# Local-attention layers of a fused transformer kernel: one block for all turns, batched Gelus, waits for weights at their first use

## What was changed

All turns and the block ahead of them now stand in one block, with semaphores that count through. A class lays out the jobs of each turn. In the turns with attention:

- The gate and value of a block of 128 hidden columns are one job, `up`; ScalarE copies its 512 columns of PSUM to SBUF. The six Gelus run one after the other behind the last exponentials of the turn (slot 5), in place, and VectorE multiplies all six in slot 6. The down projection of both tiles is one job in slot 7.
- The ups start in slot -1 instead of 1. The q, k, v of the next item are in slots 8 and 9, with five banks of PSUM instead of two.
- The last tile of an item is shifted and normalised at the end of its own turn instead of at the start of the next; its transposes are the first thing of the next turn.
- Weights are waited for where they are used. The first load of q, k and v is cut in three, each with its own semaphore; rotary tables and head scales are loaded from ScalarE's queue; the tables of layer 1 are made in the first turn with attention.
- The value and gate parts that are 42 rows high are multiplied at 42 rows, and no memset of their padding is left.

```diff
 QK_RING = 4
-FFN_STEPS = (1, 2, 3, 4, 5, 5)
-DOWN_STEP = 6
+TAIL_BANKS = [0, 1, 2, 6, 7]
+FFN_STEPS = (-1, 0, 1, 2, 3, 4)
+WO_STEP, GELU_STEP, DOWN_STEP = 5, 5, 7
+NORM_STEP, TABLE_STEP = 7, 4
...
+class Turn:
+
+
+    def __init__(self, i):
+        self.cur, self.prev, self.ahead = (n if 0 <= n < ITEMS else None for n in (i, i - 1, i + 1))
+        self.attend = self.cur is not None
+        self.last = PAIRS + 1
+        self.slots = range(-2, self.last + 1) if self.attend else [-2]
+        self.jobs = {s: [] for s in self.slots}
+        self.u0 = PAIRS * max(0, i)
+        self.r0 = QK_RING * (i + 1)
+        cur, prev, ahead = self.cur, self.prev, self.ahead
+        if prev is not None:
+            self.at(-2, ("hT", 0, prev))
+            for f in range(FT):
+                self.at(FFN_STEPS[f], ("up", f, prev))
+        if self.attend:
+            self.at(WO_STEP, ("wo", first_tile(cur), cur))
+        if prev is not None:
+            self.at(DOWN_STEP, ("down", 0, prev))
+        if ahead is None:
+            if self.attend:
+                self.at(self.last, ("wo", first_tile(cur) + 1, cur))
+            return
+        t0, t1 = tiles(ahead)
+        q, k, v, qT, kT = ([(w, t, ahead) for t in (t0, t1)] for w in ("q", "k", "v", "qT", "kT"))
+        zT = ("zT", 0, ahead)
+        if not self.attend:
+            self.at(-2, zT, q[0], k[0], v[0], q[1], k[1], v[1], qT[0], kT[0], qT[1], kT[1])
+        elif prev is None:
+            self.at(-1, zT, q[0])
+            for s, job in enumerate((k[0], q[1], k[1], v[0])):
+                self.at(s, job)
+            self.at(4, v[1], qT[0], kT[0])
+            self.at(5, qT[1], kT[1])
+            self.at(self.last, ("wo", first_tile(cur) + 1, cur))
+        else:
+            self.at(DOWN_STEP, zT)
+            self.at(self.last - 1, q[0], k[0])
+            self.at(self.last, q[1], ("wo", first_tile(cur) + 1, cur), k[1], v[0], v[1], qT[0], kT[0], qT[1], kT[1])
+
+    def at(self, slot, *some):
+        self.jobs[slot if self.attend else -2] += some
+
+    def banks(self, slot):
+
+        if self.attend and (slot < self.last - 1 or self.prev is None or self.ahead is None):
+            return JOB_BANKS
+        return TAIL_BANKS if self.prev is not None else list(range(8))
+
+    def held(self, s):
+
+        if not self.attend or s not in self.jobs or s == self.last:
+            return []
+        keys = [job for job in self.jobs[s] if job[0] in "qk"]
+        return keys[1:] if s == self.last - 1 else keys
+
+    def taken(self, s):
+
+        return self.held(s - 1) + [job for job in self.jobs[s] if job not in self.held(s)]
+
+
+def layer(item):
+    return item // HALVES
+
+
+def first_tile(item):
...
-        with nc.Block(no_gpsimd_drain=True) as block:
-            @block.gpsimd
...
-        ph.clear()
...
+        all_loaded = [(loaded[l], 16 * len(parts[l])) for l in range(L)]
+
+        turns = [Turn(i) for i in range(-1, ITEMS + 1)]
+        order, bank_of, prior, last_in, placed = [], {}, {}, {}, Counter()
+        for n, slot, job in job_order(turns):
+            tn = turns[n]
+            banks = tn.banks(slot)
+            bank = banks[placed[tuple(banks)] % len(banks)]
+            placed[tuple(banks)] += 1
+            bank_of[job], prior[job] = ps[:, bank, :], last_in.get(bank)
+            last_in[bank] = job
+            order.append(job)
+        number = {job: i for i, job in enumerate(order)}
+        by_act = ("v", "qT", "kT", "up")
...
-        def turn(cur, prev, ahead):
...
-            with nc.Block(no_gpsimd_drain=True) as block:
...
+        with nc.Block(no_gpsimd_drain=True) as block:
+            @block.sync
+            def _(sp):
+                for i in range(3):
+                    cols = slice(i * INNER, (i + 1) * INNER)
+                    sp.dma_start(wqkv[:, 0, :, cols], a["L0_ffn_wqkv"][0].rearrange("(t p) n -> p t n", p=P)[:, :, cols]) \
+                      .then_inc(qkv_in[i], 16)
...
+                def bias(item):
+
+                    pool.wait_ge(hn_done, HW * (item + 1))
+                    pool.wait_ge(*shifted_by(item, 1))
+                    pool.wait_ge(*all_loaded[layer(item)])
+                    mine = slice(first_tile(item), first_tile(item) + HW)
+                    dst = stream(item)[:, mine, :]
+                    if layer(item) == L - 1:
+                        nc.gpsimd.tensor_tensor(dst, dst, z[:, mine, :], ALU.add).then_inc(summed_z, 1)
+                        pool.wait_ge(summed_z, item - (L - 1) * HALVES + 1)
+                    nc.gpsimd.tensor_tensor(dst, dst, b2[:, layer(item), :].unsqueeze(1).to_broadcast([P, HW, C]),
...
+                def gelu(item, f):
+                    rows = up_rows(f)
+                    act.wait_ge(*out_of(("up", f, item)))
+                    nc.scalar.activation(up[0:rows, f, 1, :], up[0:rows, f, 1, :], ACT.Gelu,
+                                         bias=b1[0:rows, layer(item), 1, f:f + 1]).then_inc(gelu_done, 1)
...
+                act.dma_start(raw[:].rearrange("p a b t d -> p (a b) t d"),
+                              a["rotary"].rearrange("a b (t p) d -> p (a b) t d", p=P)).then_inc(tables, 16)
+                for l in range(L):
+                    for i, n in enumerate("qk"):
+                        act.dma_start(head_scale[:, l, i, :], a[f"L0_ffn_{n}_scale"][l][None, :]
+                                      .to_broadcast([P, LD])).then_inc(tables, 16)
+                for tn in turns:
+                    if tn.prev is not None:
+                        act.wait_ge(*all_loaded[layer(tn.prev)])
+                    for s in tn.slots:
+                        if tn.attend and s >= -1:
+                            if s == -1:
+                                exps(tn, 0)
+                            if s + 2 < PAIRS:
+                                exps(tn, s + 2)
+                            if 0 <= s < PAIRS:
+                                take_probT(tn, s)
+                        for job in tn.taken(s):
+                            take(tn, job)
+                        if tn.attend and tn.prev is not None and s == GELU_STEP:
+                            for f in range(FT):
+                                gelu(tn.prev, f)
...
+                def hidden(item):
+                    dve.wait_ge(*all_loaded[layer(item)])
+                    for f in range(FT):
+                        rows = up_rows(f)
+                        dve.wait_ge(gelu_done, FT * item + f + 1)
+                        nc.vector.scalar_tensor_tensor(
+                            out=up[0:rows, f, 0, :], in0=up[0:rows, f, 0, :], scalar=b1[0:rows, layer(item), 0, f:f + 1],
+                            in1=up[0:rows, f, 1, :], op0=ALU.add, op1=ALU.mult).then_inc(hid_done, 1)
+
...
+                for tn in turns:
+                    for s in tn.slots:
+                        if tn.attend and s >= -1:
+                            if s == -1:
+                                maxima(tn, 0)
+                            if s + 2 < PAIRS:
+                                maxima(tn, s + 2)
+                            if s + 1 < PAIRS:
+                                divide(tn, s + 1)
+                            if s >= 2:
+                                take_outputs(tn, s - 2)
+                            if any(unit(tn, job) % QK_RING == QK_RING - 1 for job in tn.held(s - 2)):
+                                scale(tn.r0 + QK_RING - 1)
+                            if s == NORM_STEP:
+                                norm(tn.cur, 0)
+                            if s == NORM_STEP + 1:
+                                normed(tn.cur, 0)
+                            if s == GELU_STEP + 1 and tn.prev is not None:
+                                hidden(tn.prev)
+                        for job in tn.taken(s):
+                            if job[0] == "down" and not tn.attend:
+                                hidden(tn.prev)
+                            take(tn, job)
+                            if job[0] == "zT" and not tn.attend:
+                                nc.vector.memset(kz[:, LH // 2 + 1:], 0.0)
+                                make_tables(0)
+                        if tn.attend and tn.prev is None and s == TABLE_STEP:
+                            make_tables(1)
+                        if tn.attend and s == tn.last:
+                            norm(tn.cur, 1)
+                        if s == tn.slots[-1] and any(unit(tn, job) % QK_RING == QK_RING - 1
+                                                     for job in tn.jobs[s] if job[0] in "qk"):
+                            scale(tn.r0 + QK_RING - 1)
+                        if tn.attend and s == tn.last:
+                            normed(tn.cur, 1)
...
+                def score(tn, u):
+                    w, h = window(tn, u)
+                    c0, n = first_col(tn, u), tn.u0 + u
+                    if u == 0:
+                        pe.wait_ge(*out_of(("kT", tiles(tn.cur)[1], tn.cur)))
```

(107 more changed lines are left out.)

638 lines of the change are left out of this document (295 added, 343 removed).

## The computation

```python
def _layer(x, wqkv, qs, ksc, wo, lg, lb, w1, b1, w2, b2):
    h = shift_token(x)                      # right half of the columns taken from the token before
    q, k, v = jnp.split(h @ wqkv, 3, axis=-1)          # 8 heads of 64
    q, k = rotary_xpos(l2norm(q) * qs, l2norm(k) * ksc)
    o = local_attention(q, k, v)            # windows of 128, each looks at itself and the one before
    x = x + o @ wo
    h = shift_token(x)
    h = (h - mu) / jnp.sqrt(var + 1e-05) * lg + lb     # mu, var over the columns
    a, g = jnp.split(h @ w1 + b1, 2, axis=-1)          # 682 columns each
    return x + (a * gelu(g)) @ w2 + b2
```

## The kernel as it stood

| | |
|---|---|
| time, median of 3 runs | 1014.11 us (1010.78 to 1014.37) |
| profiled execution: its own time | 1018.21 us |
| profiled execution: span of its slowest core | 1016.6 us |
| PE busy | 777.1 us (76%) |
| VectorE (DVE) busy | 456.5 us (45%) |
| ScalarE (ACT) busy | 439.9 us (43%) |
| GpSimd (POOL) busy | 175.7 us (17%) |
| local layers, from the first weight load to the first instruction of the next phase | 354.8 to 699.4 us of the span |
| table loads of ScalarE at the exponentials' line | 16, 20.5 us |

### Profiler output for the unedited kernel

The page is one execution under the profiler, slowest core; times in us unless marked ns, Lnnn a source line. Parts: engine busy times, 40 slices in busy tenths (PEclk is TensorE's granted clock), DMA queues, the critical chain, the costliest instruction groups (busy, mean ns, idle before and its releaser), DMA issues. The chain is left out here.

```text
span 1016.6 us, 15812 instructions; the slowest of 8 cores (998.9 to 1016.6 us)
## 1 busy us (share of the span) xinstructions
PE 777.1 (76%) x4615; PEld 382.5 (38%) x4615; DVE 456.5 (45%) x784; ACT 439.9 (43%) x894; POOL 175.7 (17%) x241
## 2 busy tenths in 40 slices
PE   4538687699999872867776778756448998997998
PEld 3313232122222441344444434445111222235898
DVE  2236576577730152524253254223488887103411
ACT  1502244467688422325525435511005776881121
POOL 3411022122121032400050051011100010112200
PEclk7856787899999985878998997979656999997899
DMA  6668512811000075000000000004790034504200
GB/s 131 140 118 124 88 32 62 109 50 37 28 15 12 2 196 172 1 3 4 3 1 3 4 1 3 3 4 67 133 131 18 4 24 159 180 12 116 72 1 12
DMA packets 65984, 57.82 MB, mean 57 GB/s; under 512 B 26513, under 2 KB 56846, under 8 KB 65902
## 3 DMA queue, kind: packets, MB, share of 16 engines
q1 hardware_dynamic: 65902, 56.80, 27.5%
HBM read 45.19 MB, written 8.41 MB: 53 GB/s over the span
## 5 line engine op out<-in xcount | busy, mean ns | idle before, releaser
L773 DVE TENSOR_REDUCE first_mx<-first_ps 128x2 f32<-128x1024 f32 (+4 forms) x136 | 144.2, 1096 | 70.9 <-PE first_ps L834 38.9
L748 ACT ACTIVATE first_prob<-first_ps 128x512 f32<-128x512 f32 (+4 forms) x272 | 136.6, 562 | 84.8 <-PE first_ps L860 43.8
L773 DVE TENSOR_REDUCE last_mx<-last_ps 128x2 f32<-128x1024 f32 (+1 forms) x104 | 117.1, 1179 | 32.8 <-PE last_ps L834 32.6
L748 ACT ACTIVATE last_prob<-last_ps 128x512 f32<-128x512 f32 (+1 forms) x208 | 112.0, 599 | 39.9 <-PE last_ps L857 39.1
L1690 PE MATMUL local_ps<-local_hnT,local_w 128*128 128x256 f32 (+1 forms) x192 | 51.9, 423 | 26.2 <-ACT local_gel L1446 25.4
L857 PE MATMUL last_ps<-last_late_qpack,last_late_kpack 112*128 112x512 bf16 (+1 forms) x208 | 67.7, 400 | 3.1 <-DMA last_late_qpack<-last_m_rows 2.5
L857 PE MATMUL first_ps<-first_cross_qpack,first_cross_kpack 112*128 112x512 bf16 (+1 forms) x208 | 66.7, 392 | 2.0 <-ACT first_prob L748 1.8
L834 PE MATMUL last_ps<-last_late_kpack,last_late_qpack 48*128 48x512 bf16 (+1 forms) x256 | 45.0, 406 | 21.4 <-DVE last_mx L773 19.0
L834 PE MATMUL first_ps<-first_cross_kpack,first_cross_qpack 48*128 48x512 bf16 (+1 forms) x256 | 39.6, 358 | 27.9 <-DVE first_mx L773 12.3
L872 PE MATMUL last_ps<-last_prob,all_late_vals 128*17 128x256 f32 (+3 forms) x560 | 59.8, 500 | 1.1 <-ACT last_sums L735 0.9
L1672 PE MATMUL local_ps<-local_wqkv,local_hT 128*128 128x512 f32 x96 | 50.9, 670 | 12.3 <-DVE local_by_cos L1520 7.0
(11 more groups left out here) (305 smaller groups left out, 1199.9 us busy)
## 6 DMA issues: line engine op xcount, KB each, us to landing
tail_w<-in_L_ffn_W SPq DMA_DIRECT2D x8, 1024.0 KB, 9.2
first_cross_kpack<-cross_kspill SPq DMA_DIRECT2D x24, 200.1 KB, 10.3
last_late_kpack<-late_kspill SPq DMA_DIRECT2D x24, 200.1 KB, 11.2
moe_w<-in_L_ffn_W SPq DMA_DIRECT2D x8, 512.0 KB, 7.9
local_wqkv<-in_L_ffn_wqkv SPq DMA_DIRECT2D x2, 1536.0 KB, 8.5
local_w<-in_L_ffn_w SPq DMA_DIRECT2D x2, 1364.0 KB
late_kspill<-first_beside_parts SPq DMA_DIRECT2D x6, 300.8 KB, 5.0
first_rden<-first_den_spill SPq DMA_DIRECT2D x28, 64.0 KB, 2.2
```

The source lines that it names most:

```text
L748: nc.scalar.activation(prob[0:rows, i % PROBS, q0:T], ps[0:rows, SCORE_BANK + i % S2_RING, q0:T], ACT.Exp, scale=SCALE).then_inc(exp_done, 1)
L773: nc.vector.tensor_reduce(out, src, AX_X, ALU.max).then_inc(jobs.taken["dve"], 1)
```

## Expected

No engine is full; chains between engines and meetings bound the local layers. Start 4 us, weights' wait 9, three feed-forward turns 27: 40 us, less 2 for the last turn, 38, so 976 us, range 960 to 993.

## On the chip

Run time went down by 3.6%.

| | before | after |
|---|---|---|
| time, median | 1014.24 us | 976.45 us |
| profiled execution: its own time | 1018.21 us | 977.02 us |
| its span, slowest core | 1016.6 us | 975.4 us |

The ratio of the times is 0.9636, with a 95% interval of 0.9597 to 0.9676: the kernel is faster by 37.8 us. The forecast was 976 us. The ratios leave out three executions, of three kernels, in which the cores of one die had a lower clock and the time was some per cent longer. The slowest core had the same granted TensorE clock in both profiled executions, 0.859, so the clock does not explain the gain.

A forecast was written before the change was run, and what follows sets the result against it.

The forecast's parts named there:

- The start, 4 + 9 us: Start of the local layers: cut load and no first meeting give 4 us; no wait for both layers' weights, about 9.
- the other side: Slower kernel: unfenced loads delay rotary tables, queued Gelus stall weights and down projection, 8 us a turn, about 1021 us; chance 0.03.
- the likeliest case: Whole kernel: gains of 40 us less 2 us for the last turn, so 976 us; chance of faster 0.93.
- Slots near 4.7 us, 6 us a turn: Five slots of feed-forward turns: without table swaps PE's order sets the slot, 4.7 instead of 5.92 us, 6 us a turn.
- Ups moved to the start of the turn, 3 us a turn: First 10 us of feed-forward turns: PE works 6.31 us, so up matmuls placed there gain some 3 us.
- Meeting and last tile's norm, 2.5 us a turn: Feed-forward turns: without the meeting and the late norm of the last tile, 2.5 us more gained a turn.
- Given back by the six Gelus in a row, 2.5 us a turn: Feed-forward turns: one table load and six Gelus before pair 6's transposed weights expose some 2.5 us.
- The last stretch of a turn hardly shrinks in spite of five banks: Last 21 us of a feed-forward turn: a q and k chain over POOL (13.21 us) that hardly shrinks.
- 2 us lost in the last feed-forward to the copies: Last turn: its Gelus now have a copy ahead, which takes 2 us off the gain.

## Review

### Why the prediction was right, and which of its steps were not

**The main cause of the gain is the table swaps of ScalarE.** The kernel went from 1014.24 to 976.45 us, 37.8 us. The kernel before, with nothing changed but an Exp in place of the Gelu, so that ScalarE keeps one table, went from 1011.73 to 980.37 us: 31.4 us. Undone in the kernel after (each Gelu back between the exponentials), the swaps cost 21.4 us (993.89 where the kernel after would take 972.5 on that chip). By the rows the two differ because of where the Gelu reads; no run has the copy as its only change. In the kernel before the Gelu read PSUM and kept one of two banks busy over the load, and PE waited for Gelus 1.47 us in a slot and 25.4 us in all; in the kernel after a copy frees the bank first, the same wait is 0, and the swaps load ScalarE alone. Slots by the trace: 5.92 us before, 5.19 with swaps but with the copy, 4.02 to 4.03 without swaps, whether with the copy or without. Once the swaps are gone, the copy buys nothing in these slots.

**The time forecast, 976 us, was met, but by luck: two misses cancel.** The forecast put 13 us on the start (4 for the cut load and the first meeting, 9 for the wait for all weights) and 27 us on the three turns with a feed-forward, less 2 us in the last feed-forward: 25. In the profiled executions (medians of the cores; a stretch runs from a turn's first scores to the next turn's) the start gave 1.7 us and the three stretches 41.4 us, of which 2.4 went back in the turn without a feed-forward: 39.0, so 11 us too much was put on the one and 14 too little on the other. (The two profiled executions are 41 us apart, the medians of the times 37.8.)

- *The start, 4 + 9 us.* Wrong. The step that failed: from the two idle rows of PE it was concluded that PE's next work would be ready. The chain behind it, rotary tables to q and k to first scores, was not followed to its loads. The 9 us also came from the slowest core's idle row of 10.21 us, where the other cores idled 4.75 to 8.32, and that row was read as weights landing. It was SyncE still issuing the loads of both layers: its last issue ended at 399.64 and the first scores came at 400.78. With the weights' loads no longer fenced off, they run beside the tables and head scales on the other queue; VectorE stood 11.54 us for them, and its first table instruction came 21.5 us after the start of the layers instead of 15.7. With one wait that keeps the weights back until the tables have landed, the start fell from 41.7 to 33.5 us, 9.9 less than the 43.4 of the kernel before and nearer to the 13 forecast, and the kernel took 965.11 us, 7.4 less than the kernel after on that chip. The delay had been named as a way to the other side, but the likeliest case had no price for it; and the price of that other side, 1021 us, does not follow from its 8 us a turn, as three turns of 8 us make 1000 us from 976, or 1038 from 1014. The Trainium skill states in "DMA: Bandwidth & Descriptors", section "Queues, rings and completion order", that each DMA engine round-robins between the queue rows that have work, packet by packet; the run fits this, as the tables came 6 us sooner with the other queue held back.
- *Slots near 4.7 us, 6 us a turn.* The mechanism was right and the size too small: 4.03 us, 1.9 us less in each of five slots, 9.5 us a turn. Among the terms of a turn this one was mis-sized most. The 4.7 is what PE's rows of one slot add up to (scores 1.12, mask 0.38, transposes 0.60, up 1.89 to 1.97, weighing 0.66). But these rows overlap in the trace: after the change the scores of a slot start at 470.10, the mask 0.96 us later at 471.06 though the scores' row is 1.12 us long, and from scores to scores it is 4.03 us. Distances between starts should have been taken, not lengths. The window read for the forecast said it as well: PE busy 19.30 of 28 us is 4.08 us of a slot of 5.92.
- *Ups moved to the start of the turn, 3 us a turn.* Wrong: with the ups back in slots 1 to 5 the kernel took 974.03 us, no change from 972.5 beyond the noise. Slots without an up then pass faster (2.16 us instead of 3.24 from slot 0 to slot 1), so nothing is won by filling them.
- *Meeting and last tile's norm, 2.5 us a turn.* About the right size in these turns by the traces, for the norm alone, but its price elsewhere was left out. All five meetings put back cost 6.0 us by the times, with intervals that overlap at their ends, and 2.8 by the length of the local layers in the traces, none of it in the turns with a feed-forward. Moving the norm of the last tile back as well as the ups left the ratio at 0.9652, where it was with the ups alone; in the traces the feed-forward stretches are 3.0, 4.4 and 4.3 us longer with it and the one without is 8.1 shorter. The forecast had the gain in the three turns and nothing for what the norm at the end of the turn without a feed-forward costs.
- *Given back by the six Gelus in a row, 2.5 us a turn.* Too much, by the rows; no run tests it alone. In the 12 us from the batch to the end of the down projection PE is busy 10.15 us, and the longest idle row there, 1.61 us, waits for the attention's output, not for a Gelu. The down projection starts 3.0 us after the first Gelu and takes the hidden blocks as they come.
- *The last stretch of a turn hardly shrinks in spite of five banks.* Right: 24.7 us before and 25.0 after, on the chain of q and k over GpSimd.
- *2 us lost in the last feed-forward to the copies.* Too much: on the slowest core, from its first transposes to the next phase it took 22.2 us before (677.28 to 699.47) and 22.5 after (632.71 to 655.18).

**How the parts add up.** In the stretches behind the start the Exp in the kernel before takes off 32.7 us (54.7, 78.2, 76.3, 89.3 to 55.0, 67.7, 64.0, 79.1), and the whole change 39.0. The 6 us between them are what the meetings, the last tile's norm and the order of jobs leave together. No run separates these three to better than 3 or 4 us, so how the 6 us split stays open.

The price of a switch was taken from the trace, 1.28 us a load. The Trainium skill, "ScalarE: Activation LUTs", section "What ACT_TABLE_LOAD costs", adds a drain of about 1.38 us to each, 2.66 us in all. This case does not show it: with the Gelus in the slots a load ends at 467.88 and its first exponential begins at 467.90, the load before the Gelu begins 0.08 us after the copy ends, and the whole slot of 5.19 us holds two loads and 2.6 us of other work. By the page's figure that slot would be 7.9 us, an estimate from it. The measurement decides.

### What to carry to other kernels

Count the table loads of ScalarE inside a software pipeline and multiply them by their row (here 27 of 1.283 us, 34.6 us, and the stretches that held them 33.0 us shorter without them); where two functions share a loop but not a table, collect one of them behind the other, and if that is not possible, try a copy of its input out of PSUM first, so that the swap does not hold a bank (slots of 5.19 us with it, 5.92 without). When a fence in front of loads is dropped, ask which small load the next chain needs and put it ahead of the large ones; here removing the fences had shortened the start by 1.7 us, and one wait in the right place by 8.2 more. A meeting waits for what an engine has yet to issue, too, and not only for what has yet to land. A forecast that is met should be checked stretch by stretch: two errors, of some 11 and 14 us, had cancelled here.

### What the runs showed of the hardware that was not expected

- Between the exponentials and the Gelus the copies ran without a load of their own. In the kernel after the second turn with attention starts its exponentials without any load; with the same turns in separate blocks, each block loads again at its first exponentials. The groups of that kernel at the exponentials, the Gelu and the copy of the ups:

```profile
L1400 ACT ACT_TABLE_LOAD x4 | 5.1, 1283 | 31.2 <-DVE local_nmx L1483 31.2
L1419 ACT ACT_TABLE_LOAD x3 | 3.8, 1283 | 0.1
...
L1449 ACT ACT_TABLE_LOAD x1 | 1.3, 1283 | 25.8 <-PE local_ps L1743 25.8
```

Eight loads instead of five. The Trainium skill says in "ScalarE activation tables: per-element evaluation and per-set limits", section "Table sets in the compiler and the runtime", that the back end places the table loads per block; the trace agrees. What these loads cost could not be seen: the three stretches with a feed-forward were not longer with them.
- Between SyncE's last issue and PE's first matmul behind the meeting lay 1.1 to 1.2 us on each of the eight cores.
- The first of the head-scale loads held its issuing queue for 5.36 us in the kernel after (352.21 to 357.57), on ScalarE's queue, and for 6.92 us on SyncE's before.
